# An embedding tower with three interaction layers on 8 cores: the order of row stores and loads in SyncE's queue, the ids in two loads, and the weight loads behind the first store

### What is the reference?

```python
# per batch row b: 39 fields, D = 16 values each, looked up in 39 tables
e = stack([tbl_f[ids[:, f]] for f in range(39)], axis=1)        # (2048, 39, 16)
x0 = xk = e
for idx, (W, bias) in enumerate([(w0, b0), (w1, b1), (w2, b2)]):  # W: (39, fk, 128), fk = 39, 64, 64
    z = relu(einsum('bhd,bkd,hks->bsd', x0, xk, W) + bias[None, :, None])
    if idx != 2:
        xk = z[:, :64, :]
        direct.append(z[:, 64:, :])
    else:
        direct.append(z)
z = sum(concatenate(direct, axis=1), axis=-1)                   # (2048, 256)
h = relu(concatenate([z, dense_ctx], 1) @ W_top1 + b_top1)      # 512
h = relu(h @ W_top2 + b_top2)                                   # 256
y = h @ W_top3
```

### Which lines change?

SP stores chunk c+1 between the pair loads and the `xh` loads of chunk c, for the first three chunks too. The ids come in two loads, the five columns of chunk 0 first, and GpSimd adds and looks up these before it waits for the rest. ScalarE issues all weights but w0 only when the first store has landed.

```diff
-        s_ids = sem("ids_loaded")
+        s_ids = [sem(f"ids_loaded{i}") for i in range(2)]
@@ sync
-            sp.dma_start(ids_sb[:], ids).then_inc(s_ids, 16)
+            for i, some in enumerate((slice(0, LOOKUPS), slice(LOOKUPS, N_LOOKUPS))):
+                sp.dma_start(ids_sb[:, :, some], ids[:, :, some]).then_inc(s_ids[i], 16)
...
             store_x0(0)
-            load_pair0(0)
-            for part in range(PARTS):
-                load_xh(0, part)
-            store_x0(1)
-            load_pair0(1)
-            for part in range(PARTS):
-                load_xh(1, part)
-            store_x0(2)
-            store_x0(3)
-
-            sp.wait_ge(s_wlow, PIECES)
-            load_pair0(2)
-            for part in range(PARTS):
-                load_xh(2, part)
+            for c in range(AHEAD):
+                load_pair0(c)
+                store_x0(c + 1)
+                if c == AHEAD - 1:
+
+                    sp.wait_ge(s_wlow, PIECES)
+                for part in range(PARTS):
+                    load_xh(c, part)
@@ gpsimd
-            pool.wait_ge(s_ids, 16)
-
-            pool.tensor_tensor(rows_sb[:], ids_sb[:, 0, :], ids_sb[:, 1, :], ALU.add).then_inc(s_rows, 1)
-            pool.wait_ge(s_rows, 1)
+            for i, some in enumerate((slice(0, LOOKUPS), slice(LOOKUPS, N_LOOKUPS))):
+                pool.wait_ge(s_ids[i], 16)
+
+                pool.tensor_tensor(rows_sb[:, some], ids_sb[:, 0, some], ids_sb[:, 1, some], ALU.add).then_inc(s_rows, 1)
+                pool.wait_ge(s_rows, i + 1)
+                for n in range(some.start, min(some.stop, GATHER_FIRST * LOOKUPS)):
+                    look_up(n)
             at = GATHER_FIRST * LOOKUPS
-            for n in range(at):
-                look_up(n)
@@ scalar
             act.dma_start(w0_swapped[0:ROWS0], w0_swp).then_inc(s_w0, 16)
 
+            act.wait_ge(s_x0[0], 16 * 3)
             for i in range(PIECES):
                 act.dma_start(stage[i], w12[:, piece(i), :]).then_inc(s_stage[i], 16)
```

### What does the profiler show before the change?

How to read it: one execution, slowest core, us unless ns; L and a number is a source line. 1 busy time by engine, 2 the same in 40 slices (tenths; PEclk the granted TensorE clock), 3 DMA queues, 4 the chain that set the end, 5 groups by cost and what they waited for, 6 DMA issues and landing times.

```text
span 371.5 us, 5453 instructions; the slowest of 8 cores (365.5 to 371.5 us)
## 1 busy us (share of the span) xinstructions
PE 326.4 (88%) x1884; PEld 295.0 (79%) x1884; DVE 231.2 (62%) x198; ACT 154.6 (42%) x266; POOL 275.8 (74%) x213
## 2 busy tenths in 40 slices
PE   0065754979799999999999999999999999999997
PEld 0044543868699999999999999999999999999985
DVE  0402624186586868686868686868686886868510
ACT  1200313235272727272726263636363635454313
POOL 2874551539689898989898989898989693939630
PEclk9996796899899999999999999999999999999999
DMA  7679699699999999999899999898989899800000
GB/s 202 192 125 210 95 198 183 128 229 234 230 199 224 190 226 184 235 204 227 170 219 176 218 187 220 176 218 178 222 172 222 177 225 198 189 1 2 1 2 0
DMA packets 36562, 63.99 MB, mean 172 GB/s; under 512 B 21771, under 2 KB 25580, under 8 KB 36406
## 3 DMA queue, kind: packets, MB, share of 16 engines
q1 hardware_dynamic: 33106, 59.49, 75.5%
q10 hardware_dynamic: 868, 3.48, 3.0%
q0 software_dynamic: 2560, 0.66, 2.4%
HBM read 62.58 MB, written 1.03 MB: 171 GB/s over the span
## 4 chain that ended last, share of the span: by engine, by line
PE 73%; DMA 14%; SPq 9%; issue 1%; POOL 1%; DVE 0%; ACT 0%
PE z L526 15%; PE z L516 11%; PE z_odd L526 9%; PE z L533 8%; PE z_even L526 8%; DMA x_rows<-emb 7%; PE z_odd L533 5%; PE z_even L533 4%; PE z L545 4%; DMA pair<-x_rows 4%; SPq L297 4%; PE z_odd L545 2%; PE z_even L545 2%; SPq L286 2%; SPq L289 2%; DMA ids_sb<-in_ids_dram 2%
## 5 line engine op out<-in xcount | busy, mean ns | idle before, releaser
L350 POOL TENSOR_TENSOR low<-prod,high 128x768 fp32r<-128x768 f32 (+1 forms) x128 | 197.0, 1559 | 59.5 <-ACT high L418 58.6
L418 ACT ACTIVATE high<-prod 128x768 fp32r<-128x768 f32 (+1 forms) x128 | 91.0, 735 | 94.1 <-DVE prod L477 89.0
L477 DVE TENSOR_TENSOR prod<-xh,xk 128x1280 f32<-128x1280 f32 x64 | 92.0, 1482 | 34.2 <-ACT xk L371 28.0
L334 POOL DMA_INDIRECT emb<-in_table_dram,rows_sb x80 | 78.2, 977 | 14.8 <-issue 11.6
L526 PE MATMUL z<-prod,w_whole 128*128 128x256 f32 x320 | 81.6, 386 | 8.4 <-ACT direct L371 5.8
L516 PE MATMUL z<-prod,w_sb 117*128 117x256 f32 (+1 forms) x224 | 59.6, 411 | 13.6 <-DVE prod L477 7.7
L526 PEld LDWEIGHTS z<-prod,w_whole 128*128 128x128 f32 x320 | 56.9, 193 | 14.8 <-ACT direct L371 6.0
L477 DVE TENSOR_TENSOR prod<-pair,x_ps 117x1024 f32<-117x1024 f32 (+1 forms) x32 | 34.2, 1084 | 53.3 <-DMA pair<-x_rows 26.8
L516 PEld LDWEIGHTS z<-prod,w_sb 117*128 117x128 f32 (+1 forms) x224 | 44.0, 207 | 20.1 <-issue 14.5
L477 DVE TENSOR_TENSOR prod<-xh,xk_odd 128x1280 f32<-128x1280 f32 x32 | 46.3, 1483 | 14.7 <-POOL low L350 7.4
L533 PE MATMUL z<-high,w_high 128*128 128x256 f32 x160 | 53.9, 362 | 1.1 <-ACT high L418 1.1
(11 more groups left out here) (63 smaller groups left out, 290.4 us busy)
## 6 DMA issues: line engine op xcount, KB each, us to landing
xh<-x_rows SPq DMA_DIRECT2D x128, 320.0 KB
pair<-x_rows SPq DMA_DIRECT2D x48, 273.0 KB
x_three<-x_rows SPq DMA_DIRECT2D x48, 39.0 KB
xh<-in_w_dram ACTq DMA_DIRECT2D x2, 640.0 KB, 9.8
w_whole<-in_w_dram ACTq DMA_DIRECT2D x1, 1280.0 KB
emb<-in_table_dram,rows_sb POOLq DMA_INDIRECT x80, 8.2
wt_sb<-in_W_top_dram SPq DMA_DIRECT2D x2, 512.0 KB
x_rows<-emb SPq DMA_DIRECT2D x16, 32.0 KB
```

The costliest lines, as they stand in the source:

```text
L334: pool.indirect_dma_start(emb[:, at, :], None, table, bass.IndirectOffsetOnAxis(ap=rows_sb[:, at:at + 1], axis=0)).then_inc(s_gather[at // ...
L350: pool.tensor_tensor(low_sub(s), prod_sub(s), high_sub(s).bitcast(F32), ALU.subtract).then_inc(s_low, 1)
L418: act.activation(high_sub(s), prod_sub(s), ACT.Copy).then_inc(s_high, 1)
L477: dve.tensor_tensor(prod_tiles(n), one, other.unsqueeze(1).broadcast_to([rows, many, W]), ALU.mult).then_inc(s_prod, 1)
```

### How long did it take before?

| what | before |
| --- | --- |
| time, median of 3 runs | 374.46 us (372.4 to 374.47) |
| the profiled execution: own time, span of its slowest core | 373.29 us, 371.5 us |
| spans of the 8 cores | 365.5 to 371.5 us |
| busy share of the span: PE / PEld / DVE / ACT / POOL | 88% / 79% / 62% / 42% / 74% |
| all transfers | 63.99 MB, mean 172 GB/s |
| ids landed; first store of x0 issued, landed | 6.66 us; 17.03 us, 19.8 us |
| per chunk: xh 8 transfers, pair 3, x0_three 3 | 320 KB, 273 KB, 39 KB each |
| weights after w0: two stages, w_whole | 640 KB each, 1280 KB |
| top weights in SP's queue behind xh of chunk 2 | 512 KB twice, and a small one |

### What happened to the run time?

Change in run time: -0.68%.

The changed kernel takes 371.53 us (median), the kernel before 374.44 us in the same series. The ratio is 0.9932, with a 95% interval of 0.9908 to 0.9957: faster by 0.7%, 2.5 to 3 us, where 1.9% had been forecast. The profiled execution took 370.71 us, and its slowest core's span is 368.9 us. (Executions in which one die ran at a lower clock are left out of every ratio here; the run with the queue's order alone kept only two executions for that reason.)

What follows compares the result with a forecast made beforehand. Transfers bound the start, TensorE the steady part. First store at 15 us plus 75 us of transfers put chunk 3's pair at about 90 us instead of 97; those 7 us reach the end: 367.5 us, range 361 to 373.5.

Steps and rivals of the forecast that it cites:

- the store behind the xh loads starved the queue, and its new place ends that: SP's queue at the start: 154 GB/s from 38 to 58 us against 228 when full; should stay full from first store.
- the transfers from the first store to the pair of chunk 3: SP and ScalarE loads: 15.8 MB at an estimated 210 GB/s, 75 us; pair lands at about 90 us instead of 97.
- the first store of looked-up rows: Start of the kernel: fewer ids and no competing weights bring its landing from 19.8 to an estimated 15 us.
- absorbed, as the pair of chunk 1 bounds next: VectorE's first product, behind w_whole, comes at about 35 us instead of 30.2, and this delay was expected to be absorbed.
- TensorE's work is unchanged: From the landing of chunk 3's pair on, TensorE does the same work, so the 7 us reach the end.
- The strongest way to a slower kernel that was named: Weights land past 42 us, TensorE starts ten microseconds later at a 0.84-like clock, unrecovered: about 379 us; slower by over 1%: 0.10.

### Why the prediction missed

The forecast was 367.5 us, a gain of 7 us; measured were 371.53 us and a gain of 2.5 to 3. The slowest core sets the time, and the figures are of that core where no other is named.

- **Right: the store behind the xh loads starved the queue, and its new place ends that.** With the queue's order alone changed, the kernel took 365.4 and 365.8 us beside 372.2 to 374.15; with order and split ids and no held weights 366.38 us, ratio 0.982. From 38 to 58 us the transfers went from 154 GB/s before to 225 in the changed kernel. There the stores of the next chunks still take 12 to 14 us to land, but now the xh loads stand behind them, and the queue has work meanwhile.
- **Right in the sum, in part by luck: the transfers from the first store to the pair of chunk 3.** 15.8 MB at an estimated 210 GB/s were to take 75 us; the pair was multiplied at 94.39 us, 74.5 us after the first store. But in that time the core moved 16.8 MB at 226 GB/s: both terms were too low, and their errors cancel. At least a part of the extra bytes is chunk 3's xh loads, which are issued from 82.32 us on, before the pair has landed, and weren't counted.
- **Mis-sized: the first store of looked-up rows was to land at 15 us instead of 19.8 ("I estimate, to 15").** It landed at 19.88 us on the slowest core, as before (19.8), and at 17.0 us on the median core (19.9 before). The 5 KB load of the first ids landed at 6.57 us, no earlier than the 80 KB load's 6.66; the five lookups still stand 1.25 us apart; and the store itself took 4.3 us instead of 2.8. So the pair came at 94.4 and not at 90 us. The weights wait for this same landing, so it moved the first product too: w_whole landed 20.65 us after it. On the three cores where the first store landed at 15.8 to 16.5 us the first product began at 32.5 to 35.5 us, the pair of chunk 3 was multiplied at 90.7 to 91.9, and the spans are 364.8 to 366.1 us; on the two where it landed at 18.8 and 19.9 us they are 368.1 and 368.9 us. So this term carries a good part of the miss.
- **Wrong: VectorE's first product, which stands behind w_whole in its program, would come at 35 us instead of 30.2, and this would be "absorbed, as the pair of chunk 1 bounds next".** This is the step that failed. The first product began at 40.87 us, not at 35, because w_whole landed at 40.5 us: 17.9 us from its issue, sharing the engines with pair and xh. In all kernels with the queue's new order, layer 0 of chunk 2 follows the first layer 0 on TensorE after 36.5 to 38.3 us (changed kernel 42.24 to 78.81, without the held weights 32.72 to 69.54, with them early but the first product put off 41.80 to 78.90). In the changed kernel TensorE has no gap from there on, so the delay is passed on whole: the pair of chunk 3 alone would have let that chunk begin at 95.8 us, and it began at 97.50. A kernel with early weights in which only the first product was put off to 40.4 us took 370.7 us, ratio 0.993, against 366.4 us and 0.982 without that. Nor was "TensorE's work is unchanged" from the pair of chunk 3 on quite so: chunk 3 took 18.7 us at a granted clock of 1.00, before 20.4 us at 0.91, and this is 1.7 us of the gain of 2.5.
- **The strongest way to a slower kernel that was named (TensorE starts ten microseconds late and doesn't recover, 379 us) happened in its first half.** TensorE began 10.6 us late, at a clock of 0.69 and 0.79 of full speed until 74 us, a mix of its 1.2 and 2.4 GHz levels. But the time did not rise, since the kernel before had spent 45.4 us from the first layer 0 to that of chunk 2, waiting for stores, where it now takes 37. The granted clock of that stretch doesn't tell the kernels apart: it is 0.78 before, 0.80 in the changed kernel and 0.81 in the one with early weights.

**The main cause of the outcome:** the change is two changes of opposite sign. The order of SP's queue, the next chunk's store ahead of the xh loads, is worth 1.8% (366.4 against 373.15 us). Holding the weights until the first store has landed gives back 1.1% of it (0.982 to 0.993), and by itself, in the kernel before, costs 1.7% (379.25 us).

This hold of the weights costs in two ways that end at nearly the same time, and each alone is enough on the slowest core. One is the late first product, above. The other is transfer time: from 9 to 19 us the core moves 12 GB/s instead of 185, and the weights then stand among pair and xh. They slow the lookups of chunk 1 as well: the store of that chunk, which now stands ahead of the xh loads, was issued at 28.42 us, and at 23.62 us with the weights early. With the first products put ahead of all work on the weights, the first of them began at 36.65 us and the time stayed at 0.993, now with a wait of 6.47 us for the pair of chunk 3, at 95.40 us. So, as a rule fitted to these traces, TensorE starts chunk 3 at the later of two times, its first layer 0 plus 37 and 18.7 us, or the product of the pair of chunk 3 plus 1.4 us. In the changed kernel these are 97.9 and 95.8 us (97.50 measured), without the hold 88.4 and 91.2 (91.18 measured), and with the hold and the first products put ahead 93.7 and 96.8 (96.77 measured).

The aim of the hold, a first store with free engines, is real but small: issued in the same moment as the 2.6 MB of weights the store took 14 us and landed at 28.2 us (14 us on four cores, 6.8 on three, 9.9 on one). But weights issued at the very start hardly stand in its way: in the kernel before they have landed by 16.5 us, and the store is issued at 17.03. They slow the lookups ahead of it: with the hold the store was issued at 15.56 us instead of 17.03 on the slowest core, and on the median core at 13.1 us in the changed kernel and 14.0 with the hold alone, instead of 16.8. The Trainium skill ("DMA: Bandwidth & Descriptors", section "Queues, rings and completion order") says that each DMA engine goes round-robin over the queues that have work, a packet at a time; a store of many small pieces beside large weight rows would lose its time like that. The 14 us against the 2.8 to 4.3 us of a first store with nothing large beside it agree with it; no run here shows the turns themselves.

Not settled: why the cores' first stores land from 15.8 to 19.9 us in one execution; what sets the 36.5 to 38.3 us between the first layer 0 and that of chunk 2, in which TensorE is busy for 27 to 29 us only; and what the small ids load does to the time, where the kernel with one ids load was as fast in its two executions.

### What carries over to other kernels?

Work that a queue's next step waits for goes ahead of the bulk loads in it; then the wait may stay as long as it was, since the queue is full meanwhile. Don't leave the DMA engines idle to protect one small transfer without looking first whether the bulk it is protected from is already through, and what the held loads will collide with once they start. And ask of the first item on the bounding engine what comes after it: if the engine runs without a gap from there to the end, a late start isn't absorbed, it is the loss.

### What did the runs show of the hardware?

- A 5 KB load of ids took 5.8 us from issue to landing on the slowest core while 0.8 MB of w0 was moving; the 80 KB load in its place, beside all weights, took 5.9. On the median core the addition behind the 5 KB load began at 5.0 us, behind the 80 KB load at 5.5, and at 5.6 with the weights held there too. A sixteenth of the bytes bought about half a microsecond on the median core and 0.1 us on the slowest.
- GpSimd's addition of 128x80 ids took 0.35 us, and that of 128x75 took 0.35 to 0.36 us on all cores of the changed kernel, but 0.35 to 1.66 us on those of the same kernel without the hold. The one of 128x5 took 0.20 us on seven cores of the changed kernel and 1.15 us on the slowest. No run shows what sets such an outlier; here it cost the slowest core 1 us ahead of its lookups.
- A store of 63 KB landed 2.8 to 4.3 us after its issue with nothing large beside it, on the slowest core of seven of the eight kernels (all but the one that issued it together with the weights). With weights or xh loads in flight it took 7.8 us (chunk 1, order alone), 13 to 15 us (changed kernel and before) and 22.3 us (weights held, old order). Its size is the same each time, its company differs.
- After a stretch in which TensorE had waited 1.90 us for chunk 3's product, the kernel before spent 20.4 us on that chunk at a granted clock of 0.91; the changed kernel came to it without a wait and spent 18.7 us at 1.00. With the weights early the wait was 1.71 us, and the chunk took 19.1 us at 1.00. What makes the difference between the last two and the first, no run isolates.
